# Gelu by its Tanh formula in seven of eight MLP tiles, and the low parts of the activations on GpSimd

### What is the reference?

```python
gate = jnp.einsum('th,nh->tn', xt, Wg)      # 2048 columns
up = jnp.einsum('th,nh->tn', xt, Wu)
gelu = jnp.tanh(0.7978845608028654 * (gate + 0.044715 * gate ** 3)) * gate * 0.5 + gate * 0.5
inter = gelu * up
out = jnp.einsum('tn,hn->th', inter, Wd)
...
x = x + 0.5 * _L0_ffn_ref(_layernorm(x), ...)
x = x + _L0_attn_ref(_layernorm(x), Wqkv, b_qkv, Wout, b_out)
x = x + 0.5 * _L0_ffn_ref(_layernorm(x), ...)
```

### What does the change do?

In the seven tiles after the first, ScalarE makes the square of the gate bank into a new buffer qb (two of 512 columns), and a plain copy of it into gb. VectorE makes (square + 1/0.044715) times gate into qb, ScalarE takes Tanh of it with a scale, VectorE multiplies gate by up into tb, and then (tanh + 1) times tb into tb. The factor 0.5 of Gelu is taken at the addition to X (0.25 instead of 0.5). The low part il is computed on GpSimd, where it was on VectorE. The first tile is as before.

```diff
@@ -42,6 +42,8 @@
 EPS = 1e-5
+CUBE = 0.044715
+TANH_SCALE = 0.7978845608028654 * CUBE
...
+        qb, e = place("qb", [P, 2, TILE], F32, e)
...
@@ -347,13 +354,21 @@
                     pool.tensor_tensor(weights(w, c, par, 1), split2(wf[:, r % 2, par, :], w),
                                        weights(w, c, par, 0).bitcast(F32), ALU.subtract).then_inc(w_lo, 1)
 
+            def inter_low(t, k):
+                for n in range(NT):
+                    pool.wait_ge(hi_done, NT * t + n + 1)
+                    pool.tensor_tensor(il[:, n % 3, :], tb[:, n % 2, :], ih[:, n % 3, :].bitcast(F32),
+                                       ALU.subtract).then_inc(lo_done, 1)
+                    if n == 4:
+                        inv_std(k + 1)
+
             inv_std(0)
             for r in range(len(ROUNDS)):
                 w_low(r)
                 if r == 7:
                     inv_std(1)
             with pool.Fori(0, TILES - 1) as i:
-                inv_std(2 + i)
+                inter_low(1 + i, 1 + i)
             pool.wait_ge(x_done, 2 * TILES)
             pool.memset(Vx[:, :, :, :, 3 * HD], 1.0).then_inc(vx_ones, 1)
 
@@ -398,7 +413,7 @@
             for b in range(2):
                 step(TILES - 1, b, True)
             with pool.Fori(0, TILES) as i:
-                inv_std(2 * TILES + 1 + i)
+                inter_low(TILES + i, 2 * TILES + i)
 
 
         @block.scalar
@@ -420,7 +435,13 @@
                     act.wait_ge(g_ready, NT * t + n + 1)
                     if n >= 2 or not first:
                         act.wait_ge(inter_done, NT * t + n - 1)
-                    act.activation(gb[:, n % 2, :], ps[:, 4 + n % 2, :], ACT.Gelu_apprx_tanh).then_inc(gelu_done, 1)
+                    if first:
+                        act.activation(gb[:, n % 2, :], ps[:, 4 + n % 2, :], ACT.Gelu_apprx_tanh).then_inc(gelu_done, 1)
+                    else:
+                        act.activation(qb[:, n % 2, :], ps[:, 4 + n % 2, :], ACT.Square).then_inc(sq_done, 1)
+                        act.activation(gb[:, n % 2, :], ps[:, 4 + n % 2, :], ACT.Copy).then_inc(gelu_done, 1)
+                        act.wait_ge(cube_done, NT * (t - 1) + n + 1)
+                        act.activation(qb[:, n % 2, :], qb[:, n % 2, :], ACT.Tanh, scale=TANH_SCALE).then_inc(tanh_done, 1)
                     if first and n == 0:
                         w_high(2)
                     if first and n - 1 in ROUND_AT:
@@ -584,18 +605,34 @@
 
             def ffn_tile(t, k, tile, nxt, first=False):
                 for n in range(NT):
-                    dve.wait_ge(u_ready, NT * t + n + 1)
-                    dve.wait_ge(gelu_done, NT * t + n + 1)
-                    if n >= 2 or not first:
+                    if first:
+                        dve.wait_ge(u_ready, NT * t + n + 1)
+                        dve.wait_ge(gelu_done, NT * t + n + 1)
+                        if n >= 2:
+                            dve.wait_ge(hi_done, NT * t + n - 1)
+                            dve.wait_ge(lo_done, NT * t + n - 1)
+                        dve.tensor_tensor(tb[:, n % 2, :], ps[:, 6 + n % 2, :], gb[:, n % 2, :],
+                                          ALU.mult).then_inc(inter_done, 1)
+                    else:
+                        dve.wait_ge(sq_done, NT * (t - 1) + n + 1)
+                        dve.wait_ge(gelu_done, NT * t + n + 1)
+                        dve.scalar_tensor_tensor(out=qb[:, n % 2, :], in0=qb[:, n % 2, :], scalar=1.0 / CUBE,
+                                                 in1=gb[:, n % 2, :], op0=ALU.add, op1=ALU.mult).then_inc(cube_done, 1)
+                        dve.wait_ge(u_ready, NT * t + n + 1)
                         dve.wait_ge(hi_done, NT * t + n - 1)
                         dve.wait_ge(lo_done, NT * t + n - 1)
-                    dve.tensor_tensor(tb[:, n % 2, :], ps[:, 6 + n % 2, :], gb[:, n % 2, :],
-                                      ALU.mult).then_inc(inter_done, 1)
+                        dve.tensor_tensor(tb[:, n % 2, :], ps[:, 6 + n % 2, :], gb[:, n % 2, :],
+                                          ALU.mult).then_inc(prod_done, 1)
+                        dve.wait_ge(tanh_done, NT * (t - 1) + n + 1)
+                        dve.wait_ge(prod_done, NT * (t - 1) + n + 1)
+                        dve.scalar_tensor_tensor(out=tb[:, n % 2, :], in0=qb[:, n % 2, :], scalar=1.0,
+                                                 in1=tb[:, n % 2, :], op0=ALU.add, op1=ALU.mult).then_inc(inter_done, 1)
                     if first and n in ROUND_AT:
                         dequant(ROUND_AT[n])
-                    dve.wait_ge(hi_done, NT * t + n + 1)
-                    dve.tensor_tensor(il[:, n % 3, :], tb[:, n % 2, :], ih[:, n % 3, :].bitcast(F32),
-                                      ALU.subtract).then_inc(lo_done, 1)
+                    if first:
+                        dve.wait_ge(hi_done, NT * t + n + 1)
+                        dve.tensor_tensor(il[:, n % 3, :], tb[:, n % 2, :], ih[:, n % 3, :].bitcast(F32),
+                                          ALU.subtract).then_inc(lo_done, 1)
                     if first and n == 6:
                         dve.wait_ge(x_rest, 16)
                     if n == (7 if first else 4):
@@ -610,7 +647,8 @@
                         xt = X[:, bass.ds(SUB * tile + 2 * h, 2), :]
                         if part == 1:
                             dve.wait_ge(xa_done, 2 * t + h + 1)
-                        dve.scalar_tensor_tensor(out=xt, in0=ps[:, 2 * h:2 * h + 2, D * part:D * part + D], scalar=0.5,
+                        dve.scalar_tensor_tensor(out=xt, in0=ps[:, 2 * h:2 * h + 2, D * part:D * part + D],
+                                                 scalar=0.5 if first else 0.25,
                                                  in1=xt, op0=ALU.mult, op1=ALU.add).then_inc(done, 1)
 
             stats(0, 0)
```

More of the change, by code:

```diff
@@ L162, in macaron_kernel @@
         gelu_done = sem("gelu_done")
+        sq_done = sem("sq_done")
+        cube_done = sem("cube_done")
+        tanh_done = sem("tanh_done")
+        prod_done = sem("prod_done")
         inter_done = sem("inter_done")
```

### What did one profiled run look like?

The page is one execution under the profiler, slowest core; times in us unless marked ns, Lnnn a source line. Parts: engine busy times, 40 slices in busy tenths (PEclk is TensorE's granted clock), DMA queues, the critical chain, the costliest instruction groups (busy, mean ns, idle before and its releaser), DMA issues.

```text
span 852.7 us, 13000 instructions
## 1 busy us (share of the span) xinstructions
PE 767.7 (90%) x4648; PEld 624.4 (73%) x4648; DVE 469.1 (55%) x872; ACT 338.3 (40%) x517; POOL 136.8 (16%) x122
## 2 busy tenths in 40 slices
PE   3999999999999958787787878979999999999997
PEld 2777888888888845575565655658888888888886
DVE  7998643443443466667767767644434434434443
ACT  3443522323332226546545655453233333323222
POOL 4554000000000022413413323220000000000000
PEclk9999999999999976978977985559999999999999
DMA  6222000000000092605605416000000000000000
GB/s 207 90 99 68 10 1 1 0 0 0 0 0 0 2 111 39 75 16 63 72 11 67 61 16 76 2 3 0 1 1 25 0 0 25 0 0 25 0 0 25
DMA packets 22699, 25.33 MB, mean 30 GB/s; under 512 B 2408, under 2 KB 19304, under 8 KB 22632
## 3 DMA queue, kind: packets, MB, share of 16 engines
q1 hardware_dynamic: 22672, 24.98, 17.0%
HBM read 9.83 MB, written 2.10 MB: 14 GB/s over the span
## 4 chain that ended last, share of the span: by engine, by line
PE 74%; DVE 9%; DMA 5%; issue 5%; SPq 3%; ACT 3%; POOL 0%; DVEq 0%; ACTq 0%
PE ps L784 42%; PE ps L795 13%; PE ps L797 7%; DMA KS<-HL 4%; SPq L284 2%; PE ps L777 2%; PE ps L895 2%; PE ps L871 2%; PE ps L900 2%; PE ps L866 2%; ACT Pf L478 1%; DVE dT L571 1%; DVE mx L653 1%; DVE yn L556 1%; PE ps L917 1%
## 5 line engine op out<-in xcount | busy, mean ns | idle before, releaser
L784 PE MATMUL ps<-yT,WG 128*128 128x512 f32 x768 | 201.9, 398 | 1.7 <-issue 1.7
L784 PE MATMUL ps<-yT,WU 128*128 128x512 f32 x768 | 197.9, 393 | 2.7 <-POOL WU L347 2.7
L592 DVE TENSOR_TENSOR tb<-ps,gb 128x512 f32<-128x512 f32 x128 | 88.3, 690 | 184.3 <-PE ps L784 177.4
L795 PE MATMUL ps<-WD,ih 128*128 128x512 f32 x512 | 185.9, 397 | 1.6 <-DVE il L597 0.9
L784 PEld LDWEIGHTS ps<-yT,WU 128*128 128x128 f32 x768 | 144.6, 189 | 36.2 <-POOL WU L347 3.6
L784 PEld LDWEIGHTS ps<-yT,WG 128*128 128x128 f32 x768 | 137.9, 190 | 33.3 <-issue 2.1
L433 ACT ACTIVATE ih<-tb 128x512 fp32r<-128x512 f32 x128 | 80.9, 632 | 184.3 <-DVE tb L592 184.3
L797 PE MATMUL ps<-WD,il 128*128 128x256 f32 x512 | 143.9, 281 | 0.0
L597 DVE TENSOR_TENSOR il<-tb,ih 128x512 fp32r<-128x512 f32 x128 | 91.5, 715 | 83.0 <-ACT ih L433 83.0
L423 ACT ACTIVATE gb<-ps 128x512 f32<-128x512 f32 x128 | 76.5, 598 | 145.2 <-PE ps L784 145.2
L795 PEld LDWEIGHTS ps<-WD,ih 128*128 128x128 f32 x512 | 96.4, 188 | 24.4 <-issue 1.7
(11 more groups left out here) (87 smaller groups left out, 822.3 us busy)
## 6 DMA issues: line engine op xcount, KB each, us to landing
QS<-HL SPq DMA_DIRECT2D x48, 128.0 KB, 4.6
KS<-HL SPq DMA_DIRECT2D x48, 128.0 KB, 5.9
out<-X SPq DMA_DIRECT2D x8, 256.0 KB, 2.2
X<-in_x SPq DMA_DIRECT2D x1, 1536.0 KB, 11.0
pk<-in_gate_pk SPq DMA_DIRECT2D x4, 256.0 KB, 3.2
sc<-in_gate_sc SPq DMA_DIRECT2D x4, 256.0 KB, 3.4
pk<-in_up_pk SPq DMA_DIRECT2D x4, 256.0 KB, 3.1
sc<-in_up_sc SPq DMA_DIRECT2D x4, 256.0 KB, 3.2
```

The costliest lines, as they stand in the source:

```text
L592: dve.tensor_tensor(tb[:, n % 2, :], ps[:, 6 + n % 2, :], gb[:, n % 2, :], ALU.mult).then_inc(inter_done, 1)
L784: mm = pe.matmul(out, w[:, a, kt, col], b(kt), start=(kt == 0 and j == 0), stop=(kt == KT - 1 and j == 2))
L795: pe.matmul(ps[:, s, :], ih[:, n % 3, tok], WD[:, n, :, :], start=(n == 0), stop=False, skip_group_check=True)
```

### How fast was the old version?

| | before |
|---|---|
| device time, median of three | 855.39 us |
| the three executions | 852.11, 855.39, 855.99 us |
| span of the profiled execution | 852.7 us |
| PE busy | 767.7 us (90%) |
| DVE busy | 469.1 us (55%) |
| ACT busy | 338.3 us (40%) |
| POOL busy | 136.8 us (16%) |
| chain that ended last | PE 74%, DVE 9%, DMA 5%, issue 5% |
| PE over 200 to 300 and 700 to 800 us | busy 100%, granted clock 1.00 |
| mean granted clock | 0.916 |

### What was expected?

TensorE's 4.18 us per step was taken as the bound outside the first tile. Tile ends, 5.1 to 5.4 us against 5.02, plus some tenths, lose 0.4 to 1.0 us over seven tiles, 3 to 7: 860 us, range 853 to 874.

### Faster or slower?

Slower: a run takes 1.0% more time than it did.

The kernel became slower: 863.33 us median (862.16 to 863.71, four executions) against 854.05 us (852.11 to 855.99, four executions) on the same chip. The ratio is 1.0102, with a 95% interval from 1.0075 to 1.0129. The profiled executions have spans of 852.7 us before and 861.1 us after, 8.4 us apart, and they show where the time went.

The account below looks back on a forecast made before the run.

Parts of the forecast that it names:

- mid-tile costs nothing: Mid-tile steps after the first tile: the new chain's period of 3.8 to 4.0 us fits TensorE's 4.18, latency mostly hidden.
- the cube at 0.69 us: VectorE's cube product in each step of the new Gelu chain, taken as 0.69 us.
- the wait at an ordinary tile's end: Tile end: chain 3.9 us plus GpSimd's subtraction 1.15 to 1.49, against 5.02 available: 0.1 to 0.4 us late.
- the first down groups of the next tile: Some tenths of a us added for first down groups, giving 0.4 to 1.0 us lost per tile.
- the same sum for all seven tiles: Each of the seven later tiles loses 0.4 to 1.0 us, together 3 to 7 us.
- the lag of a tile's start: Tile start, two steps without down product: more than 0.1 to 0.4 us late if its lag isn't made up by tile's end.
- The other side: Tile ends: VectorE released from the subtraction and the moved low part start the next tile earlier, giving 850 us.
- The bad case of table loads: Chain above 4.18 us from slow hand-overs or table loads in the loop: at 4.5, about 5 us a tile, 890 us.

### Why was the prediction right in its direction and low in its size?

The forecast was 860 us, from 853 to 874, most likely slower by over 0.5%. Measured were 863.33 us against 854.05, 1.0% slower. The loss was forecast at some 5 us (3 to 7 over seven tiles) and was 9.3. The mechanism of the ordinary tile ends was foreseen, and about half of the loss was not: it stands in the second tile.

**The main cause** is the end of the seven later tiles: the last low part of a tile comes too late for the tile's last down group (the products with the down weights that need it), and TensorE waits. Before, it was ready 1.50 us ahead of that group. The longer Gelu takes 1.12 us of this, and the subtraction on GpSimd (1.30 instead of 0.69 us) another 0.65. The other 0.24 us is about what the subtraction adds to VectorE's cube while it runs (0.91 instead of 0.69 us); this last share is argued from the two numbers and not tested alone. The low part is then 0.51 us late, and the last down group of an ordinary tile starts 0.66 us late, 0.50 of them shown as idle. In the second tile the same wait is 1.80 us, because its chain starts late and can't catch up. Neither half of the change does this alone: with the low part put back on VectorE the kernel took 855.6 us (ratio 1.0012), with Gelu put back and the low part left on GpSimd 854.4 us (1.0010), both not to be told from before, and with both 863.3 us (1.0102). In the traces the feed-forward parts lose 1.16 us with the long Gelu alone, 0.25 us with the subtraction on GpSimd alone, and 8.74 us with both. With only the last low part of each tile put back on VectorE the second feed-forward part returned from 217.36 to 214.73 us, against 214.47 before.

**Right: mid-tile costs nothing.** The prediction put a step of the new chain at 3.8 to 4.0 us, under TensorE's 4.18. It is 3.98, and TensorE waits nowhere in mid-tile once the second tile has started. It is 3.78 where the subtraction is left on VectorE. The prediction had the cube at 0.69 us; that was too low by 0.2 us a step, but this mostly uses up room: with the cube still at 0.89 us, the last low part of each tile on VectorE and the conversions of the attention's weights moved into the first tile, the kernel took 856.03 us beside 855.95 for the one before, and its feed-forward parts 1.17 us more.

**Right: the wait at an ordinary tile's end.** The prediction had the last low part (il) 5.1 to 5.4 us behind the last gate product where 5.02 were given, so 0.1 to 0.4 us late, and with some tenths for the first down groups of the next tile 0.4 to 1.0 us lost per tile. It came 5.52 us behind (711.05 to 716.57), 0.5 us late. The waits are 0.47 to 0.62 us for six of the seven tiles, and a tile lasts 0.7 to 0.9 us longer (0.85 us in the third, 0.86 in the fourth, 2.89 us for the four of the second part together). The size is right, but partly by luck: the first down groups of these tiles wait for nothing, and the slower cube, which the prediction didn't have, made up for them.

**Wrong: the second tile.** The prediction took the same sum for all seven tiles, although it named the lag of a tile's start as a risk. This term was mis-sized: the second tile costs 1.32 us at its start and 3.55 at its end, 4.9 us instead of 0.4 to 1.0, over half of the 8.4 us between the profiled executions. Its chain begins behind the conversions of the attention's weights, of which VectorE's take 2.9 us. Before the change they made the first product of this tile as late (96.80 us, 3.4 us after the start of Gelu), but the next one came 2.0 us later, the short chain had caught up by the fourth step, and nothing was lost. In the new kernel the first cube starts at 97.40, 3.4 us after Square, and a step makes up only 4.19 less 3.98, 0.2 us. At the tile's end TensorE waited 1.80 us, and then its granted clock fell to half for about 3.4 us (0.60 over 162 to 164 us and 0.54 over 164 to 166), which cost 1.7 more. With these conversions moved into the first tile the wait was 0.84 us, the clock stayed at 1.00, and the first feed-forward part was 3.75 us shorter. The median of that kernel was 861.05 us, with an interval that overlaps the change's, so the saving is shown in the part and not in the whole.

**The other side** (a freed VectorE that starts the next tile earlier, 850 us) did not come about: TensorE sets the tile's length, and VectorE isn't free, with 564.8 us busy instead of 469.1.

**The bad case of table loads** in the loop did not come about either. The trace shows three table loads of 1.28 us instead of seven, and none at the head of the tiles of the second part, where there was one each. The Trainium skill, page "ScalarE: Activation LUTs", section "Table sets: the hidden batching unit", says that exp and tanh are in one set; the trace agrees, since after the exponentials of the attention Tanh runs with no load. It gives nothing back, for those loads stood in ScalarE's idle time.

What stays open: the length of the stretch with attention, 346.26 to 352.37 us in seven profiles in which attention itself has the same code. It goes with the mean granted clock over 345 to 575 us (0.76 to 0.82), but not by it alone: at 0.76 it was 348.14 and 349.26 us in two profiles, and 351.05 and 352.37 (at 0.76 and 0.77) in the two with moved conversions. Most of the excess of these two stands in one place, between the first two groups of transposes in attention (at 330.80 and 395.14 us in the kernel before): 66.32 and 68.29 us, where the other five took 63.68 to 64.92. In the same 16 us of it (40 to 56 us behind the first of these groups) the granted clock was 0.80 and 0.73 in these two, 0.89 in the kernel before and 1.00 in the other four. Whether the moved conversions bring this about was not tried. It may be what hides a saving of 4 us in a median.

### What carries over to other kernels?

A chain that fits into the bottleneck engine's period can still cost at every place where the pipeline drains: compare its latency (first input to last output of one item), not its period (one item to the next), with the time that the last item is given there. Room at such a place is shared, and two changes that each fit may not fit together. When a chain comes near to the bottleneck's period, look for side work placed on the chain's engines: a short chain makes up such a delay in a few steps, a long one only by the small difference per step; and keep the last item of a tile on the fastest engine even when the others move.

### What did the runs show of the hardware?

GpSimd's subtraction slows some of VectorE's instructions and leaves others alone. In the new kernel the cube, with both inputs in SBUF, took 0.69 us in a step that had no subtraction beside it (at 97.40 us) and 0.91 us beside one (at 712.23). The normalisation, with one tensor input in SBUF, took 0.468 us before and 0.641 after on average; the four of a tile, with one subtraction beside them, took 2.37 us (from 682.31) instead of 1.38, and that subtraction 1.39 us instead of 1.29. The product of the up bank, which lies in PSUM, with gate never runs beside the subtraction in the new kernel. It does in the kernel that has only the subtraction on GpSimd, and there it keeps its 0.69 us:

```profile
715.06 1.29 POOL L360 TENSOR_TENSOR il<-tb,ih 128x512 fp32r<-128x512 f32 x1 [7.51 <-ACT ih L454]
...
715.56 0.69 DVE L614 TENSOR_TENSOR tb<-ps,gb 128x512 f32<-128x512 f32 x1 [1.24 <-PE ps L822]
```

The Trainium skill, page "SBUF — State Buffer", section "Who interferes with whom", says that a VectorE instruction with two SBUF inputs contends with a GpSimd instruction that reads SBUF, that one in a 2-port mode does too, and that one with at most one SBUF input and no such mode does not. The traces agree on the first and the third, and on the second if the normalisation ran in such a mode, which no trace shows. The cube loses less than the time that they share: the subtraction from 711.31 to 712.60 overlaps it for 0.37 us, and it is 0.22 us longer. Whether it stood still for a part of this or ran slower, the trace does not show.

After the one wait of 1.80 us the granted clock of TensorE was at half (1.2 GHz) for about 3.4 us; after the waits of 0.47 to 1.13 us at the ends of other tiles and in other kernels it stayed at 1.00. So this wait cost nearly twice its length, 3.5 us. It was seen in one profiled execution.
